# Input tiles that begin four rows above and six matmuls per channel; seven experts weighed as differences to an eighth

### What does this kernel compute?

```
x: (4, 128, 128, 128), channels last
n      = layernorm over channels(x)
gate_A = sigmoid(conv7x7(n, gate_A_kernel))        # depthwise, circular
gate_B = sigmoid(conv7x7(n, gate_B_kernel))
a_t, b_t = a * gate_A, conv7x7(n, B_kernel) * gate_B   # a: A_kernel alone, at 7x7 pixels of the image
h      = scan over T = 8 equal steps, in log space, of (a_t, softplus(b_t))
x      = x + h @ W_out + b_out
t      = layernorm over channels(x)
p      = softmax(t @ router_w + router_b);  top 2 of 8, normalised to sum 1
out    = x + sum over the two chosen experts e of p_e * (t @ expert_w[e] + expert_b[e])
```

### What does the change do?

The input tiles begin 4 rows (`LEAD`) above the first row of the core's output blocks instead of 8, so nine block rows hold what ten held, and the output rows of a block draw on two block rows instead of three. The seven other experts are computed as differences to the eighth, whose output (with its bias) is added with weight 1; the biases are brought into the matrices' last row, against a last channel of `xc` that is set to 1, after the last row of each matrix has been subtracted from the others. VectorE weighs 3 experts, ScalarE 4. The four other operations that build `bblk` go, and so do `w_scale`, `w_high` and `w_copy` on ScalarE, `spread_low` on GpSimd, `turn_w` and `bias` on TensorE.

```diff
-RB = HB + 2
+RB = HB + 1
+LEAD = BH // 2
-EDGE = RB // 2
+EDGE = (RB + 1) // 2
...
-    HALF = E // 2
+    BASE = E - 1
+    DV, AV = BASE // 2, BASE - BASE // 2
...
+            sp.wait_ge(abs_ready, 1)
+            sp.wait_ge(rows_zero, 1)
+            sp.dma_start(we_raw[C - 1:C].rearrange("p e c -> p (e c)"),
+                         bass.AP(tensor=expert_b.tensor, offset=0, ap=[[E * C, 1], [1, E * C]])).then_inc(rows_in, 16)
+            for p0, p1 in ((0, 112), (112, C - 1)):
+                sp.dma_start(wlast[p0:p1], bass.AP(tensor=expert_w.tensor, offset=(C - 1) * C,
+                                                   ap=[[0, p1 - p0], [C * C, E], [1, C]])).then_inc(rows_in, 16)
+            sp.dma_start(rwlast[:, :], ...).then_inc(rows_in, 16)
...
-            prepared(g.tensor_scalar(we_sc, we_raw, inv[:, EW:EW + 1], KSC, ALU.mult, ALU.mult))
+            prepared(g.tensor_tensor(we_sc, we_raw, wlast[:, :, :], ALU.subtract))
+            prepared(g.tensor_tensor(we_sc[:, 0:BASE], we_sc[:, 0:BASE],
+                                     we_sc[:, BASE].unsqueeze(1).broadcast_to([128, BASE, C]), ALU.subtract))
+            prepared(g.tensor_scalar(we_sc, we_sc, inv[:, EW:EW + 1], KSC, ALU.mult, ALU.mult))
...
-            prepared(g.tensor_scalar(eb_sc[0:96], eb_raw[0:96], inv[0:96, EB:EB + 1], KSC, ALU.mult, ALU.mult))
...
+            g.wait_ge(h_ready, CHUNKS - 1)
+            g.memset(xc[:, :, :, C - 1:C], 1.0).then_inc(ones_ready, 1)
...
                 ins = a.activation(ys[:, r, e * C:(e + 1) * C], PY[2 * (r % 2) + 1][:, e * C:(e + 1) * C],
-                                   ACT.Copy, scale=wsel[:, n % TD, r, HALF + e:HALF + e + 1])
-                if e == HALF - 1:
+                                   ACT.Copy, scale=wsel[:, n % TD, r, DV + e:DV + e + 1])
+                if e == AV - 1:
...
...
-                for e in range(HALF):
+                for e in range(DV):
                     for n, r in due_tile(u, -e):
                         weigh(n, r, e)
...
-            above = (0, BH - RAD, BH, 0)
-            own = (1, 0, BH, RAD)
-            below = (2, 0, RAD, RAD + BH)
+            upper = (0, 1, BH, 0)
+            lower = (1, 0, BH - 1, BH - 1)
             parts = ((0, 0), (0, 1), (1, 0))
...
-                terms = [(own, *parts[0]), (own, *parts[1])]
-                terms += [(rows, *part) for rows in (above, below) for part in parts]
-                terms += [(own, *parts[2])]
+                terms = [(rows, *part) for rows in (upper, lower) for part in parts]
                 for t, ((s, lo, hi, u), xl, wl) in enumerate(terms):
                     ins = p.matmul(into[:, :, :, lo:hi], XN[:, c, xl, s * WB:s * WB + NBLK],
-                                   taps[:, :, :, u:u + hi - lo, wl], start=t == 0, stop=t == len(terms) - 1)
+                                   taps[:, :, :, u:u + hi - lo, wl], start=t == 0, stop=t == len(terms) - 1,
+                                   skip_group_check=True)
...
-            def bias(n):
-                p.wait_ge(wTs_ready, n + 1)
-
-                projection_read(issued(n, BIAS, PROJECT))
+            def base(n):
+                p.wait_ge(xTl_ready, n + 1)
+
+                projection_read(issued(n, BASE_MM, PROJECT))
                 wait_from_one(p, acc_init, n)
-                p.matmul(PW, wTs[:, :], bblk[:, :, :], start=True, stop=True).then_inc(pb_done, 1)
+                for r in range(R):
+                    hi, lo = xTh[:, n % TD, r], xTl[:, n % TD, r]
+                    p.matmul(PW[:, r], hi, weh[:, BASE], start=True, stop=False)
+                    p.matmul(PW[:, r], hi, wel[:, BASE], start=False, stop=False)
+                    ins = p.matmul(PW[:, r], lo, weh[:, BASE], start=False, stop=True)
+                ins.then_inc(base_done, 1)
...
                 for s in range(2):
-                    bank = PY[2 * (r % 2) + s]
+                    bank = PY[2 * (r % 2) + s][:, 0:(DV, AV)[s] * C]
                     p.matmul(bank, hi, wh[s], start=True, stop=False)
                     p.matmul(bank, hi, wl[s], start=False, stop=False)
                     ins = p.matmul(bank, lo, wh[s], start=False, stop=True)
```

More of the change, by code:

```diff
@@ L98, in metaformer_half_image @@
         xload = hsf[0:KP, 0:XB * nbuf].rearrange("p (s b c) -> p s b c", s=XB, b=LNB)
-        raw = sb("raw", [128, 2 * E * C + 8 * C + 2 * E], f32)
+        raw = sb("raw", [128, 2 * E * C + 7 * C + 2 * E], f32)
         rw = raw[:, :]
@@ L115, in metaformer_half_image @@
         eb_raw = part(C)
-        eb_sc = part(C)
         w_raw = part(C)
@@ L135, in metaformer_half_image @@
         RC = R * C
-        ys = wk[:, 0:R * HALF * C].rearrange("p (r n) -> p r n", r=R)
+        ys = wk[:, 0:R * AV * C].rearrange("p (r n) -> p r n", r=R)
         xc = wk[:, 4 * RC:6 * RC].rearrange("p (s r c) -> p s r c", s=2, r=R)
@@ L166, in metaformer_half_image @@
         brow = sb("brow", [128, C], bf16)
-        bblk = sb("bblk", [96, R, C], f16)
-        eb_hi = sb("eb_hi", [96, C], f16)
-        bmask = sb("bmask", [96, R], f32)
+        wlast = sb("wlast", [128, E, C], f32)
+        rwlast = sb("rwlast", [128, E], f32)
         rb4 = sb("rb4", [128, R, E], f32)
@@ L183, in metaformer_half_image @@
         sc = sb("sc", [128, 8], f32)
-        NSG, SBV, ISE, SR, SEB, KWE = range(6)
+        NSG, SBV, ISE, SR, SBASE = range(5)
         kraw = sb("kraw", [128, 4, KS, KS], f32)
@@ L237, in metaformer_half_image @@
         maxima_in = sem("maxima_in")
+        rows_in = sem("rows_in")
+        rows_zero = sem("rows_zero")
         corner_in = sem("corner_in")
@@ L324, in metaformer_half_image @@
         w_ready = sem("w_ready")
[L325 to L329, removed]
+        ones_ready = sem("ones_ready")
+        base_done = sem("base_done")
         moe_done = sem("moe_done")
@@ L347, in wait_from_one @@
                 eng.wait_ge(s, value)
-        NW_IN, NM_IN = 3, 3
+        NW_IN, NM_IN, NL_IN = 3, 3, 4
         CORNER_STEPS = [q for q in range(Q) if q * R // BH > BW - 1 - KS]
-        PREP_ALL = 19
+        PREP_ALL = 17
         CORNER_TURN = 12
@@ L361, in negatives @@
             return sum(1 for k in range(m) if negative_on_v(k) == on_v)
-        SETUP_STEPS = 8
+        SETUP_STEPS = 7
         QB = 4
@@ L412, in metaformer_half_image @@
         SHARE_SUM, SHARE_A, SHARE_B, SPREAD, SPREAD_SUM = 24, 21, 19, 17, 16
-        W_SCALE, W_HIGH, SPREAD_LOW, TURN_W, W_COPY, BIAS, START_SUM = 14, 12, 12, 8, 9, 3, 3
+        BASE_MM, START_SUM = 3, 3
         SUM_PAIRS, SUM_TILE, FINAL = -8, -12, -23
@@ L451, in _ @@
             sp.dma_start(rw_raw, router_w).then_inc(maxima_in, 16)
-            sp.dma_start(eb_raw[0:96], bass.AP(tensor=expert_b.tensor, offset=0, ap=[[0, 3 * R], [C, E], [1, C]]))\
-              .then_inc(maxima_in, 16)
+            sp.dma_start(eb_raw[0:E], expert_b).then_inc(maxima_in, 16)
             for k in range(4, XB):
@@ L489, in _ @@
             sp.dma_start(brd, bass.AP(tensor=b_out.tensor, offset=0, ap=[[0, 128], [1, C]])).then_inc(weights_in, 16)
+            sp.wait_ge(abs_ready, 1)
[5 more added lines that the diff above has]
+                                                   ap=[[0, p1 - p0], [C * C, E], [1, C]])).then_inc(rows_in, 16)
+            sp.dma_start(rwlast[:, :], bass.AP(tensor=router_w.tensor, offset=(C - 1) * E, ap=[[0, 128], [1, E]]))\
+              .then_inc(rows_in, 16)
             rb_src = bass.AP(tensor=router_b.tensor, offset=0, ap=[[0, 128], [0, R], [1, E]])
@@ L549, in _ @@
                 g.memset(toep[:, t].bitcast(f32), 0.0).then_inc(toep_zero, 1)
+            g.memset(wlast[:, :, :], 0.0).then_inc(rows_zero, 1)
             def ln_apply(k):
@@ L593, in _ @@
             g.wait_ge(scales_ready, 1)
-            g.wait_ge(mask_ready, 1)
+            g.wait_ge(rows_in, 16 * NL_IN)
             g.wait_ge(ln_lo, LN_STEPS)
-            prepared(g.tensor_scalar(we_sc, we_raw, inv[:, EW:EW + 1], KSC, ALU.mult, ALU.mult))
+            prepared(g.tensor_tensor(we_sc, we_raw, wlast[:, :, :], ALU.subtract))
+            prepared(g.tensor_tensor(we_sc[:, 0:BASE], we_sc[:, 0:BASE],
+                                     we_sc[:, BASE].unsqueeze(1).broadcast_to([128, BASE, C]), ALU.subtract))
+            prepared(g.tensor_scalar(we_sc, we_sc, inv[:, EW:EW + 1], KSC, ALU.mult, ALU.mult))
             prepared(g.tensor_copy(weh[:, :, :], we_sc))
             prepared(g.tensor_tensor(wel[:, :, :], we_sc, weh[:, :, :], ALU.subtract))
-            prepared(g.tensor_scalar(rw_sc, rw_raw, inv[:, RW:RW + 1], KSC, ALU.mult, ALU.mult))
+            prepared(g.tensor_tensor(rw_sc, rw_raw, rwlast[:, :], ALU.subtract))
+            prepared(g.tensor_scalar(rw_sc, rw_sc, inv[:, RW:RW + 1], KSC, ALU.mult, ALU.mult))
             prepared(g.tensor_copy(rwh[:, :], rw_sc))
             prepared(g.tensor_tensor(rwl[:, :], rw_sc, rwh[:, :], ALU.subtract))
```

(67 more changed lines are left out.)

16 lines of the change are left out of this document (1 added, 15 removed).

### What did one profiled run look like?

The page is one execution under the profiler, slowest core; times in us unless marked ns, Lnnn a source line. Parts: engine busy times, 40 slices in busy tenths (PEclk is TensorE's granted clock), DMA queues, the critical chain, the costliest instruction groups (busy, mean ns, idle before and its releaser), DMA issues.

```text
span 303.9 us, 9135 instructions; the slowest of 8 cores (299.4 to 303.9 us)
## 1 busy us (share of the span) xinstructions
PE 229.6 (76%) x2215; PEld 148.8 (49%) x2215; DVE 248.7 (82%) x982; ACT 231.6 (76%) x647; POOL 184.5 (61%) x392
## 2 busy tenths in 40 slices
PE   0004565587999999999778889978898787878771
PEld 0001222237999999747655545535554453333220
DVE  2859899981267998875889999998999999998875
ACT  2377889981499899975888898967898878876662
POOL 8832121449999881061235776767678768777773
PEclk9999958997999999999999999989999999999998
DMA  6982511640556653095000100001010100000011
GB/s 153 269 264 40 191 23 25 208 154 2 157 198 213 214 202 132 11 332 214 1 4 0 39 33 5 36 36 37 2 38 36 39 35 36 24 16 35 37 37 69
DMA packets 13458, 27.31 MB, mean 90 GB/s; under 512 B 4617, under 2 KB 6431, under 8 KB 13407
## 3 DMA queue, kind: packets, MB, share of 16 engines
q1 hardware_dynamic: 13407, 26.74, 27.2%
HBM read 21.81 MB, written 4.93 MB: 88 GB/s over the span
## 4 chain that ended last, share of the span: by engine, by line
DVE 34%; PE 29%; issue 24%; ACT 3%; DMA 3%; SPq 3%; DVEq 2%; POOL 0%; ACTq 0%; POOLq 0%
PE PS L1340 18%; DVE work L1248 16%; DVE stats L1036 4%; PE PS L1425 4%; DMA hs<-xb 3%; DVE stats L1177 2%; DVE mi L1220 2%; PE PS L1374 1%; DVE mx L1208 1%; PE PS L1415 1%; DVE XN L1171 1%; ACT hs L773 1%; ACT work L912 1%; DVE mv L1189 1%; SPq L451 1%
## 5 line engine op out<-in xcount | busy, mean ns | idle before, releaser
L894 ACT ACTIVATE work<-PS,wsel 128x128 f32<-128x128 f32 x256 | 81.5, 369 | 17.4 <-PE PS L1417 16.0
L1248 DVE SCALAR_TENSOR_TENSOR work<-PS,wsel,work 128x128 f32<-128x128 f32 x256 | 84.3, 342 | 10.8 <-PE PS L1417 2.9
L1415 PE MATMUL PS<-weh,XN 128*128 128x512 f16 x128 | 48.8, 381 | 22.2 <-DVE work L1248 21.9
L1340 PE MATMUL PS<-toep,XN 128*128 128x48 f16 (+1 forms) x1152 | 55.5, 214 | 1.6 <-DVE XN L1085 1.6
L1340 PEld LDWEIGHTS PS<-toep,XN 128*128 128x128 f16 x1152 | 55.4, 102 | 1.9 <-issue 1.9
L1416 PE MATMUL PS<-wel,XN 128*128 128x512 f16 x128 | 48.8, 381 | 0.0
L1417 PE MATMUL PS<-weh,XN 128*128 128x512 f16 x128 | 48.7, 380 | 0.0
L680 POOL TENSOR_TENSOR work<-work 128x512 f32<-128x512 f32 x31 | 39.3, 1268 | 3.4 <-ACT work L894 2.7
L1415 PEld LDWEIGHTS PS<-weh,XN 128*128 128x128 f16 x128 | 12.4, 97 | 42.7 <-issue 35.1
L1305 PE MATMUL PS<-XN,perm 128*128 128x512 f16 x40 | 18.3, 458 | 13.6 <-DVE XN L1080 6.0
L912 ACT ACTIVATE work<-XN,nmr,rstd 128x128 f32<-128x128 f32 x64 | 28.0, 504 | 0.0
(11 more groups left out here) (163 smaller groups left out, 566.4 us busy)
## 6 DMA issues: line engine op xcount, KB each, us to landing
toep<-tap_table SPq DMA_DIRECT2D x64, 169.8 KB
hs<-xb SPq DMA_DIRECT2D x10, 512.0 KB, 7.1
XN<-xt SPq DMA_DIRECT2D x8, 512.0 KB, 8.9
y<-work SPq DMA_DIRECT2D x15, 256.0 KB, 2.0
raw<-expert_w SPq DMA_DIRECT2D x1, 512.0 KB
tap_table<-toep SPq DMA_DIRECT2D x2, 238.0 KB, 5.1
hs<-xb SPq DMA_DIRECT2D x1, 320.0 KB, 3.6
tap_table<-work SPq DMA_DIRECT2D x16, 14.9 KB, 1.9
```

The costliest lines, as they stand in the source:

```text
L894: ins = a.activation(ys[:, r, e * C:(e + 1) * C], PY[2 * (r % 2) + 1][:, e * C:(e + 1) * C], ACT.Copy, scale=wsel[:, n % TD, r, HALF + e:H ...
L1248: v.scalar_tensor_tensor(out=acc[:, n % OD, r], in0=PY[2 * (r % 2)][:, e * C:(e + 1) * C], scalar=wsel[:, n % TD, r, e:e + 1], in1=acc[:, ...
L1340: ins = p.matmul(into[:, :, :, lo:hi], XN[:, c, xl, s * WB:s * WB + NBLK], taps[:, :, :, u:u + hi - lo, wl], start=t == 0, stop=t == len(t ...
L1415: p.matmul(bank, hi, wh[s], start=True, stop=False)
```

### What were the times without the change?

| what | before |
|---|---|
| time, median of 3 runs | 304.89 us |
| span of the profiled execution, slowest core | 303.9 us |
| spans of the eight cores | 299.4 to 303.9 us |
| TensorE busy | 229.6 us (76%), 2215 matmuls |
| VectorE busy | 248.7 us (82%) |
| ScalarE busy | 231.6 us (76%) |
| GpSimd busy | 184.5 us (61%) |

### Did it help?

The kernel now needs 6.7% less time.

| | before | after |
|---|---|---|
| time, median of 4 runs | 304.91 us (304.85 to 305.15) | 284.92 us (284.51 to 285.80) |
| ratio, 95% interval | 1 | 0.933 (0.928 to 0.938) |
| span of the profiled execution, slowest core | 303.9 us | 282.9 us |
| TensorE busy | 229.6 us | 216.9 us |
| VectorE busy | 248.7 us | 231.4 us |

A forecast was written before the change was run, and what follows sets the result against it. Each stage had its own limit: normalisation its step count, convolution ScalarE, experts VectorE, then TensorE. Gains of 5.3 + 5 + 15.5 = 25.8 us, less 2 us, took 304.9 to 281.0 us, range 273 to 290.

The forecast's parts named there:

- The expert steps: Projection, router and experts: ten steps gain 0.9 us and the last five 1.3 us, 15.5 us in all.
- the price of a weighing: Expert steps: each of VectorE's 64 removed weighings is worth 342 ns, 1.37 us per step, 21.9 us in all.
- the engine that sets the step: Expert steps: VectorE is the limit before; after the change TensorE limits a step, from about 9.2 to about 8.3 us.
- The convolution: Convolution stage: by count 55.5 us of matmuls shrink to 37 us, but ScalarE's limit leaves a gain of about 5 us.
- the idle start: Start of the convolution: ScalarE, busy 0.69 of 4 us, waits for the first chunks; about 5 us can be collected.
- The 2 us put aside: Taken off the gain: 2 us for longer GpSimd preparation, added small loads in the queue and a tail of ScalarE's weighings.
- The normalisation: Normalisation of the tiles: ten steps in place of eleven, so the convolution begins about 5.3 us earlier.
- The strongest way to a slower kernel: Expert steps: idler TensorE gets a lower clock; at 0.75 throughout, 10.5 us per step, about 313 us; slower had chance 0.04.

### Why the prediction held, and where its steps missed

The kernel became 20.0 us faster (304.9 to 284.9 us). About 15 us of it came because VectorE weighs three experts per tile and no longer four, and 4 us because the normalisation has ten steps and no longer eleven. 281.0 us had been forecast. The parts don't miss alike.

**The expert steps: main cause right, the price of a weighing and the engine that sets the step wrong.** These are the steps of projection, router and experts, from the first transpose of `h` to the end. It was forecast that 64 of VectorE's 256 weighings go, that each is worth its whole 0.34 us, 1.37 us per step, that TensorE stops the step at 8.3 us, and that the steps gain 15.5 us. They gained 16.7 us, from 168.8 to 152.1 us. With one such weighing per tile put back, with factor zero, and all the rest of the change kept, they took 167.3 us again and the kernel 301.2 us; so the weighings are worth 15.2 us. The steady steps went from 7.98 to 9.05 us in that run: a weighing costs 0.27 us, since VectorE starts its next operation 0.26 us after the start of one that lasts 0.34 us. And TensorE doesn't stop the step: with a third of the expert products left out its busy time fell from 39.1 to 32.4 of 40 us without moving the step of 8.0 us or the time (285.5 us). VectorE, at 38.9 of 40 us in both, is still the limit. One error made the gain too large, the other too small; that they nearly cancel is luck.

The other 1.5 us are not the weighings'. In the kernel before, one small operation of VectorE, begun 0.03 us after a GpSimd operation of 1.26 us, took 1.26 us in place of 0.15 on every core, and its step 10.2 to 10.6 us where most take 9.0 to 9.3. In the kernel after no step is lengthened like this, nor in the two kernels with only the tiles changed or with the weighing put back. This is read from the traces; no run tests it alone.

**TensorE's clock in the expert steps** doesn't enter the gain, as it cost both kernels about the same. In the kernel after it fell to 1.2 GHz once on six of eight cores, after TensorE had stood idle for 2.1 to 2.6 us before the first transpose of `h`; these took 152.0 to 152.3 us, the other two 150.7 and 150.8 us. In the kernel before that idle time was about 0.3 us, but the clock fell once on five cores further on in the steps; these took 168.8 to 169.0 us, the other three 167.3 to 167.5 us. Cores with a fall compared with cores with one, and cores without with cores without, give 16.7 to 16.8 us both times.

**The convolution: the step that failed.** The stage runs from its first matmul to the first transpose of `h`. The forecast took the time of TensorE's work from the number of matmuls, 768/1152, to 37 us, left most of that gain to ScalarE's limit, and took 5 us at the start. The stage went from 63.7 to 63.6 us. First, the price goes largely with the columns, and both versions move 672 columns per channel. Before, a matmul of 128 columns was followed by another such after 72 ns on average, one of 48 columns by another such after 36 ns; after, a matmul of 112 columns takes 61 ns where nothing interrupts them (2.93 us for a chunk of eight channels, 48 matmuls). So six matmuls cost 366 ns and the nine before 424 ns (3.39 us for a chunk), 14% less and not a third. The Trainium skill, "TensorE: Matmul & The Clock Gate", section "Back-to-back issue gap", gives about 81 ns per matmul for a sustained stream of weight loads and matmuls of 128 columns; the trace has 72 ns, and the measurement decides. Second, ScalarE needs about 3.2 us per chunk whatever TensorE does (so with three quarters of the tap loads left out, where from the third chunk on it waits for nobody), and TensorE's old 3.39 us was less than 0.2 us above that. Third, the idle start was read from one core whose clock stood at 0.77; the other seven had ScalarE at 1.2 to 1.8 of the same 4 us, not at 0.69, and the first chunk became only 0.4 us faster (3.6 to 3.2 us, median). With the new tiles and their six matmuls alone, and the experts as before, the stage took 61.8 us, 1.9 us less.

**What took those 1.9 us back.** The 2 us put aside for longer preparation and added loads were of the right size, and sat mostly in the convolution. GpSimd's two new subtractions of 1024 and 896 columns run beside VectorE's operations, of which one took 2.94 us against 1.90 without them, and ScalarE waits behind VectorE. Leaving them out brought the stage to 61.8 us and the kernel to 282.6 us. On the four cores that nothing else held up it was 60.6 to 61.0 us; on three others TensorE then waited 5.0 to 6.9 us for the loads of the taps, which is the next limit behind the subtractions. By the Trainium skill, "SBUF — State Buffer", section "Who interferes with whom", a VectorE operation with two inputs in SBUF contends with a GpSimd operation that reads SBUF. The trace agrees: the operation stretched to 2.94 us has two SBUF inputs, and the one behind it, with an input from PSUM, took its usual 0.74 us. But two such inputs aren't the only way to be held up: the operation ahead of it, with a single SBUF input, took 2.43 us beside the first subtraction and 0.43 us in most other chunks.

**The normalisation: right mechanism, mis-sized.** A step less was forecast to be worth 5.3 us, the distance of two statistics runs. It was worth 4.4 us (69.9 to 65.5 us, medians) with the tiles' part alone and 4.0 us in the whole change. Before the change the last statistics run does start 5.3 us after the one ahead of it on every core, but the time from the start of the last run to the first convolution matmul grew from 20.8 to 21.6 us with the new tiles, which the forecast had left out. The 0.4 us between 4.4 and 4.0 are within the scatter of the cores (63.1 to 67.1 us in the kernel after). In their direction: the new loads of the matrices' last row, broadcast to 127 partitions, went in front of the input rows, two of these landed after 13.9 us in place of 4.1, and on four of the eight cores a statistics run began up to 1.6 us late.

**The strongest way to a slower kernel** was a lower clock in all the expert steps. It didn't come: a fall lasted some 3 us and cost 1.5 us, and nearly as many cores had one before the change.

Left open: why those 20.8 us became 21.6, why the old kernel's two operations of VectorE and GpSimd meet in one step only, and what sets the 36, 61 and 72 ns of matmuls of 48, 112 and 128 columns.

### What carries over to other kernels?

When several engines are each over 90% busy, a busy share doesn't tell which one sets the pace; take away work of one of them, or put it back, and see whether the step moves. Price an operation by the distance of two starts in a full stretch, not by its length, when the engine overlaps them. Don't scale a stage by its count of instructions when the columns stay the same: compare the time per instruction in a stretch without gaps. Compare cores on which the clock fell with cores on which it fell too. Setup work given to an idle GpSimd isn't free while VectorE is near the critical path, and a broadcast load placed ahead of the input stream delays the stream.

### What did the runs show of the hardware that was not expected?

- Matmuls of 112 float16 columns, with taps as the strided moving operand and a weight load each, start every 61 ns at 2.4 GHz; before, those of 128 columns started 72 ns and those of 48 columns 36 ns apart.
- VectorE's operations on PSUM and SBUF of 128x128 float32 last 0.34 us each, and the next one starts 0.26 us after the start of the last; putting 64 of them back cost 15.2 us and not 21.9.
- An idle time of TensorE of 2.1 to 2.6 us was followed by a clock of 1.2 GHz on six cores of the changed kernel, one of 1.7 and one of 0.3 us weren't. With twelve tap loads left out all eight cores were idle for 2.6 us, and core 2 still kept 2.4 GHz; so the length alone doesn't decide it.
- VectorE operations that take 0.43 us (in most chunks) and 1.15 us (in the chunks ahead) took 2.43 and 2.94 us beside wide two-input operations of GpSimd, and one of four columns per partition took 1.26 us in place of 0.15 beside one of 1.26 us.
- With 508 KB in pieces of 512 bytes, broadcast to 127 partitions, ahead of them, 512 KB input transfers landed after 13.9 us in place of 4.1 (6.3 us in the kernel with the tiles' part alone, without these loads).
